# The first layer norm waits for the identity matrix alone, on a semaphore of its own

## The chip, the cores and the metric

The kernel runs on one core of a Trainium2 chip. The metric is the device time of one execution in microseconds: 2970.39 us, the median of three runs (2967.32 to 2973.62).

## The reference, cut to what matters

Two decoder layers, pre-norm, on x of 4 x 1024 x 256, with a context of 4 x 154 x 256:

```python
x = x + L0_attn(layernorm(x))                # 16 heads, causal, keys and values gated by a geometric memory
x = x + L0_xattn(layernorm(x), ctx, ctx)     # rotary cross-attention
x = x + L0_ffn(layernorm(x))                 # ternary weights, depthwise convolution, silu
x = x + L1_attn(layernorm(x))
x = x + L1_xattn(layernorm(x), ctx, ctx)
x = x + L1_ffn(layernorm(x))                 # 16 experts, top 2, and a shared one
```

The change touches only what is done once, ahead of the four batches: the loading of the constants, the first batch's first layer norm, and the preparation of the ternary weights, whose scale is the mean of their absolute values.

## The kernel before, in words

The program is one stream of instructions for each engine, written out by hand, with semaphores between them. A setup runs once; then four trips, one for each batch, run through all the layers; a last part scatters the experts' results.

In the setup SyncE (SP) issues all loads in one order (`setup_sync`): x and the context of batch 0, the identity matrix, w1T and w2T of the feed-forward layer, then the first group of constants (`FIRST`, semaphore `first_constants_loaded`), then a second group of 34 (`constants_loaded`), of which "twice" (L337) is the last. A DMA raises its semaphore by 16 as it lands, and all DMAs of a group raise one semaphore, so a wait for it is a wait for all of them.

VectorE takes statistics of four row tiles (L456, L461), waits for ScalarE's square root (L481 in `root_scalar`, which `norm_scalar` calls), finishes the inverse root (L468 to L471), writes the normed rows (L476), and does the same for four more. TensorE transposes the rows against the identity (L499 in `turn_tensor`) and ScalarE copies the transposed tiles to xT (L506 in `turn_scalar`). VectorE then sums absolute weights (L385); TensorE totals these over the partitions (L348) and folds a bias into an output bias (L360 in `fold_tensor`, here with in_vb and out0); VectorE adds the fold (L366) and quantises the weights (L392 to L395).

ScalarE, behind its last transpose copy, has two sigmoids (L407, L408) and then the issue of one large DMA from its own queue (L410): 12.1 MB of blank rows into the array "sorted", which the experts fill much later. It is waited for at L2265 only.

In trip 0 TensorE goes on with the context's transposes (L2465), the point projections (L1059, L1062) and twelve projections into q, k and the geometric keys (L1048). Ahead of the seventh, in `gated_tensor`, it waits for the second group of constants and folds two more biases (L360 again):

```python
                if n == 6 and m.trip == 0:

                    pe.wait_ge(*at_setup("constants_loaded"))
                    pe.wait_ge(*at("points_copied", NT // 2 - 1))
                    fold_tensor(1, 4)
                    fold_tensor(2, 5)
```

VectorE takes these two folds in at L366, between the norms of the lines and their inverse. The products of the lines are then transposed (L1122), copied (L1196) and scanned (L1318).

Of the kernel before, what the change touches and what calls it, by code (L numbers as in the profile page):

```python
# [53 lines left out]
class Marks:  # L54
# [14 lines left out]
    def up(self, name, *key, by=1):  # L69
        self.count[name] = self.count.get(name, 0) + by  # L70
        self.values[(self.trip, name, *key)] = self.count[name]
        return self.sem(name), by

    def at(self, name, *key):
        return self.sem(name), self.values.get((self.trip, name, *key), 1)
# [48 lines left out]
def widen(ap, n):  # L124
    shape = list(ap.shape)
    shape[-1] = n
    return ap.broadcast_to(shape)
# [113 lines left out]
def build_program(nc, io, known):  # L241
    ctx = ExitStack()
    with ctx:
        out_stored = ctx.enter_context(nc.semaphore("out_stored"))
        m = Marks(nc, ctx, known)
        up, at, at_before, at_setup = m.up, m.at, m.at_before, m.at_setup
# [8 lines left out]
        resident = {}  # L255
# [3 lines left out]
        ident = resident["ident"]  # L259
# [27 lines left out]
        def load_next(b, tag):  # L287

            for i0 in (0, NT // 2):
                nc.sync.dma_start(x_next[:, i0:i0 + NT // 2, :], io["x"][b:b + 1, P * i0:P * (i0 + NT // 2), :].rearrange("b (i p) d -> p (b i) d", p=P)) \  # L290
                    .then_inc(*up(X_LOADED[i0 != 0], tag, by=16))
            for i, n in enumerate(CTX):
                nc.sync.dma_start(ctx_rows[0:n, i:i + 1, :], io["ctx"][b:b + 1, P * i:P * i + n, :].rearrange("b p d -> p b d")) \
                    .then_inc(*up("context_loaded", tag, by=16))
# [3 lines left out]
        def own(ins, *event):  # L298

            name, *key = event or ("dve_step",)  # L300
            ins.then_inc(*up(name, *key))
            dve.wait_ge(m.sem(name), m.count[name])
# [19 lines left out]

        def setup_sync():
            load_next(0, "first")
            nc.sync.dma_start(resident["ident"][:, :], io["r_ident"]).then_inc(*up("first_constants_loaded", by=16))
            nc.sync.dma_start(w1f, io["w1T"]).then_inc(*up("feed_loaded", 0, by=16))
            nc.sync.dma_start(w2f, io["w2T"]).then_inc(*up("feed_loaded", 1, by=16))
            nc.sync.dma_start(tri, io["r_tri"]).then_inc(*up("first_constants_loaded", by=16))
            nc.sync.dma_start(earlier, io["r_earlier"]).then_inc(*up("first_constants_loaded", by=16))
            for name in FIRST[1:]:  # L330
                t = resident[name]
                nc.sync.dma_start(t[tuple(slice(None) for _ in t.shape)], io["r_" + name]).then_inc(*up("first_constants_loaded", by=16))
            for name, t in resident.items():
                if name not in FIRST:
                    nc.sync.dma_start(t[tuple(slice(None) for _ in t.shape)], io["r_" + name]).then_inc(*up("constants_loaded", by=16))

            nc.sync.dma_start(small[:, 520:520 + 2 * NT], io["r_twice"]).then_inc(*up("constants_loaded", by=16))  # L337
# [1 line left out]
        OUT_STORED = 2 * 16  # L339

        def setup_tensor():
            pe.wait_ge(*at("first_constants_loaded"))
            for j in range(NT // 2):
                turn_tensor("first", j)
            for k in range(2):
                pe.wait_ge(*at("turned", "first", k))
                pe.wait_ge(*at("weights_summed", k))
                nc.tensor.matmul(bank(k)[:, 0:1], ones[:, :], small[:, k:k + 1], start=True, stop=True) \  # L348
                    .then_inc(*up("weights_totalled", k))
            pe.wait_ge(*at("turned", "first", 2))  # L350
            fold_tensor(0, 2)


# [3 lines left out]
        def fold_tensor(j, place):  # L357
            bias, w, _ = FOLDED[j]
            for k in range(KD):
                ins = nc.tensor.matmul(bank(place)[:, 0:D], widen(resident[bias][:, k:k + 1], P), resident[w][:, k, :], start=(k == 0), stop=(k == KD - 1))  # L360
            ins.then_inc(*up("biases_folded", j))

        def fold_vector(j, place):
            out = resident[FOLDED[j][2]]
            dve.wait_ge(*at("biases_folded", j))
            nc.vector.tensor_tensor(out[:, :], out[:, :], bank(place)[:, 0:D], ALU.add).then_inc(*up("biases_added", j))  # L366
# [5 lines left out]
        def setup_vector():  # L372
            own(nc.vector.memset(ones[:, :], 1.0))
            nc.vector.memset(rounders[:, 0:1], ROUND)
            nc.vector.memset(rounders[:, 1:2], -ROUND)
            own(nc.vector.memset(rounders[:, 2:3], LN_EPS / 4))
            nc.vector.memset(xT[:, :, 0:1], 0.0)
            dve.wait_ge(*at("x_loaded", "first"))
            dve.wait_ge(*at("second_x_loaded", "first"))
            for i in range(NT):  # L380
                norm_vector("first", i, x_next)
            flat = [w.rearrange("p a b -> p (a b)") for w, _ in both]
            for k in range(2):
                dve.wait_ge(*at("feed_loaded", k))
                nc.vector.tensor_reduce(small[:, k:k + 1], flat[k], AX.X, ALU.add, apply_absolute_value=True) \  # L385
                    .then_inc(*up("weights_summed", k))
            for k in range(2):
                dve.wait_ge(*at("weights_totalled", k))
                own(nc.vector.tensor_scalar(wscale[:, k:k + 1], bank(k)[:, 0:1], 1.0 / (D * HID), 1e-5, ALU.mult, ALU.max), "weights_summed", "mean", k)
            fold_vector(0, 2)  # L390
            for k, (_, wq) in enumerate(both):
                own(nc.vector.reciprocal(small[:, 2 + k:3 + k], wscale[:, k:k + 1]))  # L392
                own(nc.vector.tensor_scalar(flat[k], flat[k], small[:, 2 + k:3 + k], ROUND, ALU.mult, ALU.add))
                own(nc.vector.tensor_scalar(flat[k], flat[k], ROUND, -1.0, ALU.subtract, ALU.max))
                own(nc.vector.tensor_scalar(wq[:, :, :].rearrange("p a b -> p (a b)"), flat[k], 1.0, None, ALU.min))  # L395
            dve.wait_ge(*at("first_constants_loaded"))
            nc.vector.tensor_copy(ident_bf[:, :], ident[:, :])
            nc.vector.tensor_copy(tri_bf[:, :], tri)
            nc.vector.tensor_copy(earlier_bf[:, :], earlier)
            dve.wait_ge(*at("ones_set"))  # L400
            dve.wait_ge(*at("decays"))
            own(nc.vector.tensor_tensor(mem_rows[:, :], small[:, 32:32 + KD], resident["mem_scale_rows"][:, :], ALU.mult))

        def setup_scalar():
            act.wait_ge(*at("first_constants_loaded"))
            norm_scalar("first")
            nc.scalar.activation(decay[0:CR, :], resident["logit_rows"][0:CR, :], ACT.Sigmoid)  # L407
            nc.scalar.activation(small[:, 32:32 + KD], resident["head_logits"][:, :], ACT.Sigmoid).then_inc(*up("decays"))  # L408
            blocks_of = io["sorted"].rearrange("(n p two) c -> p n (two c)", p=P, two=2)
            nc.scalar.dma_start(blocks_of, io["blank"][0].unsqueeze(1).broadcast_to([P, BLOCKS, 2 * WIDTH])).then_inc(*up("blanked", by=16))  # L410
# [26 lines left out]
        def norm_vector(tag, i, rows=None):  # L437
            norm_stats(i, (x if rows is None else rows)[:, i, :])
            if (i + 1) % HT == 0:
                norm_half(tag, i + 1 - HT, rows)  # L440
# [54 lines left out]
        def turn_tensor(tag, j):  # L495
            pe.wait_ge(*normed(tag, 2 * j + 1))
            for a in range(2):
                for k in range(KD):
                    ins = nc.tensor.transpose(turn_bank(tag, j)[:, (2 * a + k) * P:(2 * a + k + 1) * P],  # L499
                                              xn[:, 2 * j + a, k * P:(k + 1) * P], ident[:, :])  # L500
            ins.then_inc(*up("rows_turned", tag, j))
# [521 lines left out]
        def norm_scalar(tag):  # L1023
            for half in range(2):
                root_scalar(tag, half)
                turn_scalar(tag, 2 * half)
                turn_scalar(tag, 2 * half + 1)
# [1540 lines left out]
        def sync_program(b):  # L2568
# [6 lines left out]
            expert_sync(b)  # L2575

        setup_sync()
        setup_tensor()
        setup_scalar()
        setup_vector()  # L2580
        setup_gpsimd()
        for b in range(B):
# [99 lines left out]
```

## Time and profile before

| | |
|---|---|
| median of three runs | 2970.39 us |
| the profiled execution's own time | 2972.45 us |
| its span, first to last instruction | 2971.2 us |
| TensorE busy | 2769.6 us (93%) |
| VectorE busy | 2064.1 us (69%) |
| ScalarE busy | 1736.9 us (58%) |
| GpSimd busy | 579.5 us (20%) |
| mean granted TensorE clock | 0.986 |

All times of rows are microseconds from the first instruction of the profiled execution. PE is TensorE, PEld its weight loads, DVE VectorE, ACT ScalarE, POOL GpSimd; SPq and ACTq are DMA issues of SyncE and ScalarE. "DMA" among the releasers is the landing of a transfer. The shares of the span say little for this change: it lies in the first 3% of the time, and that stretch has limits of its own.

### The profile page before, as it was taken

What the parts mean: (1) busy time and instruction counts of PE and PEld (TensorE: products, weight loads), DVE (VectorE), ACT (ScalarE), POOL (GpSimd) and SP (SyncE); (2) the same over time, 40 slices, a digit from 0 to 9 for tenths busy, and PEclk for the clock granted to TensorE, in tenths of its full rate; (3) what the DMA queues carried; (4) which work ended last, traced back from release to release, by engine and by line L of the source; (5) the groups of instructions that cost most, each with busy time, mean ns of one, the idle gap of its engine ahead of it and who ended that gap; (6) DMA issues with size and microseconds to landing.
All of it is one profiled execution on the core that took longest, in us unless ns stands there. A gap on an engine that the chain in (4) does not pass through costs nothing. (4 is left out here: it accounts for less than half of the span.)

```text
span 2971.2 us, 43096 instructions
## 1 busy us (share of the span) xinstructions
PE 2769.6 (93%) x16020; PEld 1411.5 (48%) x16020; DVE 2064.1 (69%) x4086; ACT 1736.9 (58%) x2517; POOL 579.5 (20%) x1001
## 2 busy tenths in 40 slices
PE   6999999999999999998999998999999998999697
PEld 4545443336545443326645444335654544334586
DVE  6874489857874588866884668884786558884436
ACT  2565665674565665675456565666456565666353
POOL 1221111011421201000432201000332101101265
PEclk9999999999999999999999999999999999999898
DMA  9322112202230202201321201211232301121557
GB/s 304 61 45 38 18 17 38 34 17 72 62 54 16 42 1 43 33 12 51 99 39 28 45 1 33 33 23 45 72 55 36 52 1 33 23 33 59 193 171 242
DMA packets 125941, 168.97 MB, mean 57 GB/s; under 512 B 41230, under 2 KB 65277, under 8 KB 125452
## 3 DMA queue, kind: packets, MB, share of 16 engines
q1 hardware_dynamic: 112116, 136.94, 21.4%
q10 hardware_dynamic: 6032, 12.42, 1.6%
q0 software_dynamic: 7584, 16.87, 1.6%
q8 instruction: 127, 2.08, 0.3%
q14 instruction: 82, 0.67, 0.1%
HBM read 67.51 MB, written 48.99 MB: 39 GB/s over the span
## 5 line engine op out<-in xcount | busy, mean ns | idle before, releaser
L820 DVE TENSOR_REDUCE small<-psum 128x1 f32<-128x512 f32 (+6 forms) x1856 | 1127.5, 655 | 210.1 <-PE psum L670 189.3
L780 ACT ACTIVATE work<-psum 128x1024 f32<-128x1024 f32 (+5 forms) x1024 | 917.0, 935 | 409.5 <-PE psum L700 308.4
L670 PE MATMUL psum<-work 96*128 96x512 bf16 (+4 forms) x2688 | 645.3, 309 | 33.5 <-DVE small L820 17.1
L700 PE MATMUL psum<-work 99*128 99x512 bf16 (+4 forms) x2048 | 562.7, 358 | 16.1 <-ACT work L780 12.4
L734 PE MATMUL psum<-work 128*32 128x512 f32 (+4 forms) x4480 | 508.4, 526 | 1.6 <-ACT work L780 1.4
L670 PEld LDWEIGHTS psum<-work 96*128 96x128 bf16 x2688 | 236.1, 97 | 524.0 <-DVE small L820 327.9
L700 PEld LDWEIGHTS psum<-work 99*128 99x128 bf16 (+1 forms) x2048 | 177.6, 97 | 199.1 <-ACT work L780 67.8
L836 DVE RECIPROCAL small<-psum 128x16 f32<-128x16 f32 x96 | 24.7, 258 | 271.4 <-PE psum L743 271.4
L868 POOL CAST small<-small 128x16 bf16<-128x16 f32 x96 | 18.9, 196 | 941.0 <-issue 567.0
L734 PEld LDWEIGHTS psum<-work 128*32 128x32 f32 (+1 forms) x4480 | 106.6, 108 | 176.6 <-issue 147.2
L1488 PE MATMUL psum<-ident_bf 128*128 128x512 bf16 x656 | 170.5, 382 | 5.0 <-DVE work L1611 4.5
L1048 PE MATMUL psum<-xT,qkv 128*128 128x512 f32 x256 | 114.1, 595 | 5.6 <-ACT xT L506 5.6
L859 POOL TENSOR_SCALAR_AFFINE_SELECT work<-work 128x256 f32<-128x256 f32 x160 | 64.1, 406 | 239.5 <-ACT work L780 237.1
L1048 PE MATMUL psum<-xT,work 128*128 128x512 f32 x256 | 110.5, 592 | 0.0
L2410 POOL DMA_INDIRECT chosen<-work x94 | 92.6, 986 | 62.5 <-DVE work L2385 37.6
L1488 PEld LDWEIGHTS psum<-ident_bf 128*128 128x128 bf16 x656 | 62.7, 98 | 71.2 <-issue 7.9
L2334 PE MATMUL psum<-work 128*128 128x256 f32 x376 | 89.9, 382 | 0.3 <-ACT work L2363 0.3
L499 PE MATMUL psum<-ident,xn 128*128 128x128 f32 x384 | 57.0, 286 | 32.6 <-DVE xn L476 26.5
L793 ACT COPY work<-psum 48x128 bf16<-48x128 bf16 x96 | 24.3, 253 | 107.2 <-PE psum L751 107.0
L2002 PE MATMUL psum<-rounded_work 128*128 128x512 f32 x288 | 79.5, 433 | 4.1 <-issue 3.4
L2379 DVE TENSOR_TENSOR work<-work,psum 128x256 f32<-128x256 f32 x47 | 19.8, 421 | 89.8 <-ACT work L2369 66.9
L506 ACT COPY xT<-psum 128x512 f32<-128x512 f32 x96 | 53.5, 591 | 46.3 <-PE psum L499 45.5
(351 smaller groups left out, 4053.4 us busy)
## 6 DMA issues: line engine op xcount, KB each, us to landing
work<-work SPq DMA_DIRECT2D x640, 96.0 KB, 3.0
sorted<-in_blank ACTq DMA_DIRECT2D x1, 12126.0 KB, 50.9
work<-sorted SPq DMA_DIRECT2D x47, 258.0 KB, 2.9
rows<-xn SPq DMA_DIRECT2D x16, 512.0 KB, 4.2
work<-rows SPq DMA_DIRECT2D x6, 774.0 KB, 6.9
work<-in_x SPq DMA_DIRECT2D x8, 512.0 KB, 4.3
base<-x SPq DMA_DIRECT2D x6, 512.0 KB, 3.1
work<-in_w_experts SPq DMA_DIRECT2D x2, 1536.0 KB, 12.1
```

Of the source, the lines that this page charges most:

```text
L499: ins = nc.tensor.transpose(turn_bank(tag, j)[:, (2 * a + k) * P:(2 * a + k + 1) * P], xn[:, 2 * j + a, k * P:(k + 1) * P], ident[:, :])
L670: ins = nc.tensor.matmul(dst[:, c * n:(c + 1) * n], A.q_pair[0:ROWS, slot, h, P * i:P * (i + 1)], A.k_of(pair, h)[0:ROWS, s0:s0 + n], star ...
L700: ins = nc.tensor.matmul(dst[0:size, 0:P * many].rearrange("p (i c) -> p i c", c=P), A.k_of(pair, h)[0:MORE_ROWS, P * s:P * s + size], til ...
L734: ins = nc.tensor.matmul(dst, V_head, moving, start=(s == 0), stop=(s == A.ns - 1), skip_group_check=True)
L780: nc.scalar.activation(probs[0:size, n % A.places, :, 0:P * many], banks(2 * (n % 2), 2)[0:size, :, 0:P * many], ACT.Exp, scale=DH ** -0.5 ...
L820: nc.vector.tensor_reduce(tops[:, pair % 2, places[0]:places[-1] + 1:step], src, AX.X, ALU.max) \
L859: nc.gpsimd.affine_select(out=block, in_=block, pattern=[[0, 2], [1, P]], compare_op=ALU.is_ge, fill=0.0, base=0, channel_multiplier=-1).t ...
L1048: ins = nc.tensor.matmul(out, w[:, a, P * k:P * (k + 1)], xT[:, a, 1 + HALF * half:1 + HALF * (half + 1)], start=(a == 0), stop=(a == KD - 1))
L1488: nc.tensor.matmul(bank(place).rearrange("p (a c) -> p a c", c=P), ident_bf[:, :], spread(ident_bf[:, :], 1, 4), start=True, stop=True, sk ...
L2002: ins = nc.tensor.matmul(dst, a_parts[i], b_parts[j], start=start and n == 0, stop=stop and n == 2, skip_group_check=True)
L2334: ins = nc.tensor.matmul(bank(2 + n % 2)[:, BLOCK * part:BLOCK * (part + 1)], weights[:, D * part + P * k:D * part + P * (k + 1)], block_x ...
L2410: ins = nc.gpsimd.indirect_dma_start(out=io["chosen"], out_offset=bass.IndirectOffsetOnAxis(ap=marks_of[:, WIDTH * j + D + 1:WIDTH * j + D ...
```

## The change

The identity's load raises a semaphore `ident_loaded` instead of the first group's. TensorE waits for it, and not for the whole first group, ahead of the first transposes; ScalarE no longer waits for the first group ahead of the first norm. The waits for the group are put where its other members are read: on TensorE ahead of the first fold, on ScalarE ahead of the sigmoids; VectorE has both. VectorE's wait ahead of the first weight sum is now for both loads of weights, which share one semaphore. No other instruction is added, removed or reordered within its engine.

```diff
         def setup_sync():
             load_next(0, "first")
-            nc.sync.dma_start(resident["ident"][:, :], io["r_ident"]).then_inc(*up("first_constants_loaded", by=16))
+            nc.sync.dma_start(resident["ident"][:, :], io["r_ident"]).then_inc(*up("ident_loaded", by=16))
...
         def setup_tensor():
-            pe.wait_ge(*at("first_constants_loaded"))
+            pe.wait_ge(*at("ident_loaded"))
             for j in range(NT // 2):
                 turn_tensor("first", j)
...
             pe.wait_ge(*at("turned", "first", 2))
+            pe.wait_ge(*at("first_constants_loaded"))
             fold_tensor(0, 2)
...
             for k in range(2):
-                dve.wait_ge(*at("feed_loaded", k))
+                dve.wait_ge(*at("feed_loaded", 1))
                 nc.vector.tensor_reduce(small[:, k:k + 1], flat[k], AX.X, ALU.add, apply_absolute_value=True) \
                     .then_inc(*up("weights_summed", k))
...
+            dve.wait_ge(*at("ident_loaded"))
             dve.wait_ge(*at("first_constants_loaded"))
             nc.vector.tensor_copy(ident_bf[:, :], ident[:, :])
...
         def setup_scalar():
+            norm_scalar("first")
             act.wait_ge(*at("first_constants_loaded"))
-            norm_scalar("first")
             nc.scalar.activation(decay[0:CR, :], resident["logit_rows"][0:CR, :], ACT.Sigmoid)
```

## Rows read from the trace of the kernel before

**Rows 1.** Waits, 0 to 100 us: engine line waited for: us, times, longest.

```profile
DVE small L468 <- ACT small L481: 12.6, 2, 12.2
```

**Rows 2.** Order of time, 0 to 48 us: start, us, operation [idle before].

```profile
2.88 0.36 SPq L325 DMA_DIRECT2D ident<-in_r_ident  x1
...
3.76 0.43 SPq L327 DMA_DIRECT2D work<-in_w2T  x1
...
8.58 1.28 ACT L481 ACT_TABLE_LOAD   x1 [8.58 <-DVE small L461]
...
20.38 0.30 ACT L481 ACTIVATE small<-small,rounders 128x4 f32<-128x4 f32 x1 [10.52 <-DMA out_b<-in_r_out_b]
...
27.53 4.48 DVE L385 TENSOR_REDUCE small<-work 128x1 f32<-128x2048 f32 x2
...
29.04 0.67 ACTq L410 DMA_DIRECT2D sorted<-in_blank  x1
...
30.59 0.47 SPq L337 DMA_DIRECT2D small<-in_r_twice  x1
...
32.57 2.05 PE L360 MATMUL psum<-out,in_vb 128*128 128x256 f32 x4
```

**Rows 3.** Order of time, 56 to 78 us.

```profile
56.75 0.19 PEld L360 LDWEIGHTS psum<-cross_o,cross_vb 128*128 128x128 f32 x1 [0.24 <-issue]
...
57.17 1.03 PE L360 MATMUL psum<-cross_o,cross_vb 128*128 128x256 f32 x4
...
58.24 0.42 DVE L366 TENSOR_TENSOR cross_ob<-cross_ob,psum 128x256 f32<-128x256 f32 x1
...
74.77 2.29 DVE L1318 TENSOR_TENSOR_SCAN work<-decay,work 112x1024 f32<-112x1024 f32 x1 [1.53 <-ACT work L1196]
```

**Rows 4.** DMA issues, 0 to 80 us: tiles, queue, KB each, us to landing.

```profile
sorted<-in_blank ACTq DMA_DIRECT2D x1, 12126.0 KB, 50.9
...
work<-in_w2T SPq DMA_DIRECT2D x1, 1024.0 KB, 8.0
...
ident<-in_r_ident SPq DMA_DIRECT2D x1, 64.0 KB, 4.0
...
small<-in_r_twice SPq DMA_DIRECT2D x1, 8.0 KB, 10.8
```

**Rows 5.** DMA queues: packets, MB, share of engines; 31-32 us, then 33-34 us.

```profile
q10 hardware_dynamic: 35, 0.07, 20.7%
...
q10 hardware_dynamic: 108, 0.22, 75.2%
...
q1 hardware_dynamic: 8, 0.01, 4.3%
```

**Rows 6.** DMA packets and q1, 22.95 to 42 us.

```profile
DMA packets 5022, 6.17 MB, mean 324 GB/s; under 512 B 2110, under 2 KB 2494, under 8 KB 5022
...
q1 hardware_dynamic: 3797, 3.65, 59.1%
```

**Rows 7.** DMA queues, 34.5 to 36.5 us, then 37 to 38.5 us.

```profile
q10 hardware_dynamic: 200, 0.41, 54.1%
...
q1 hardware_dynamic: 189, 0.36, 48.7%
...
q10 hardware_dynamic: 200, 0.41, 76.1%
...
q1 hardware_dynamic: 149, 0.07, 18.6%
```

**Rows 8.** DMA queue q10 alone, 45 to 75 us.

```profile
q10 hardware_dynamic: 3959, 8.17, 105.7%
```

**Rows 9.** Stretches: us, busy PE, PEld, DVE, ACT, POOL, granted clock, DMA, GB/s.

```profile
47.00:72.00 25.00, 25.00 (x70) 12.95 (x69) 24.06 (x38) 10.55 (x17) 0.00 (x0) 1.00 1.06 274
...
2788.00:2805.00 17.00, 0.16 (x1) 0.19 (x2) 0.00 (x0) 0.00 (x0) 9.80 (x10) 0.51 0.86 296
...
2805.00:2808.50 3.50, 3.25 (x12) 2.58 (x12) 0.00 (x0) 2.82 (x5) 0.00 (x0) 0.50 1.01 353
```

## The prediction

> **What bounds the kernel now.** I began with the waits of the first 100 us, because the change touches only the setup, and then read that stretch in order of time. VectorE stands for 12.2 us behind one ScalarE instruction, the square root of the first norm (L481) [rows 1]. The order of time shows its pieces: ScalarE loads the function's table at 8.58 us, right behind VectorE's variance, is done with that at 9.86 us, and starts the square root only at 20.38 us, behind the landing of a DMA, out_b [rows 2]. That is the last of the first constants, none of which the norm reads. What follows is one chain with hardly any slack: norm, transposes, weight sums, projections. TensorE is busy for all 25 us from 47 to 72 us [rows 9], and when it goes on to the products of the lines (L1122, copied at L1196), VectorE has already stood idle for 1.53 us for them, at 74.77 us [rows 3]. So in this stretch a delay or a gain of TensorE reaches the end. The chain that ended last can't confirm it, as it doesn't reach back to the setup; behind 75 us I see no wait that would take up more than a fraction of a us, so I pass shifts on at full size.
>
> The second thing to see is the DMA engines. SP's queue (q1) carries the constants; ScalarE's (q10) carries one transfer, the 12.1 MB blank that ScalarE issues at 29.04 us, behind its last transpose copy, and which lands 50.9 us later [rows 2, 4]. The engines are full the whole time. TensorE waits for the second group of constants ahead of L360 (cross_o), which starts at 56.75 us [rows 3]; their last landing is the table "twice", issued at 30.59 us and landed 10.8 us later, at 41.4 us [rows 2, 4]. That wait costs nothing today, with 15.3 us in hand.
>
> **The change part by part.**
> *The wait ahead of the norm.* The square root goes from 20.38 to 9.86 us, the end of its table load: 10.52 us earlier. The variance is there before that. For the transposes, a us or two behind the square root, the identity is next: issued at 2.88 us and landed 4.0 us later, at 6.9 us [rows 2, 4], so it is there too.
>
> *Waits moved back.* TensorE meets the first constants ahead of L360 (in_vb), at 32.57 - 10.52 = 22.0 us, past their landing at 20.4: nothing. VectorE waits for both feed weights ahead of the first sum; w2T lands at 3.76 + 8.0 = 11.8 us and the sum would start at 27.53 - 10.52 = 17.0 us: nothing [rows 2, 4]. Its added wait for the identity is met long before. ScalarE comes to its moved wait at 29.04 - 10.52 = 18.5 us and stands until 20.4 us; queued behind are two sigmoids, which only VectorE's last setup instruction (L402) and then L1318 read, and the issue of the blank. For the norm's chain this costs nothing. Were that all, the sum would be -10.5 us.
>
> *The blank, moved with ScalarE.* It is issued at about 20.4 instead of 29.04 us, 8.6 us earlier, in the middle of SP's loads. Its first packets came about 2.5 us after issue (35 from 31 to 32 us, against 108 in a full us [rows 5]), so from 22.9 us on both queues share the engines. From 22.95 us q1 still has 3797 packets, 3.65 MB, to start [rows 6]; today it moves most of them alone. The price depends on how the engines share. Where both were busy from 34.5 to 36.5 us, q1 started 189 packets and q10 200, one for one, at 95 a us; from 37 to 38.5 us, with mostly small constants (149 packets with 0.07 MB), it was 149 in 1.5 us, 99 a us [rows 7]. Small packets gain nothing by being small: 2110 of all packets of the stretch are under 512 B [rows 6], and each seems to wait for one of the blank. So 3797 / 99 = 38.4 us, and the second group lands at 22.95 + 38.4 = 61.3 us. Bounds: at the pace of q10 alone, 3959 / 30 = 132 a us [rows 8], one for one gives 28.8 us and 51.7; at 94.5 a us, 63.1. I take 99, from the stretch with the small packets, as most of what remains is a mix of both kinds.
>
> The Trainium skill ("DMA: Bandwidth & Descriptors", section "Queues, rings and completion order") says that each DMA engine takes turns between queues a packet at a time, where such a packet is a bundle of some 9 to 17 descriptors. The equal counts of rows 7 agree with turns, but not with which side has the larger bundle; if the blank has, the second group lands later than the sum above says, and that is the late rival below.
>
> *What that does.* TensorE comes to L360 at 56.75 - 10.52 = 46.2 us and now waits to 61.3 us: 15 us. Nothing covers this: behind it in TensorE's queue stand six of the twelve projections, and VectorE stands at L366, which started at 58.24 us, right behind the fold [rows 3], with ScalarE behind the projections. L360 starts 61.3 - 56.75 = 4.5 us later than today.
>
> *The clock after the wait.* TensorE idled from 2788 to 2805 us; the granted clock was half there (1.2 of 2.4 GHz), and stayed half from 2805 to 2808.5 us, with TensorE busy, before it rose [rows 9]. I expect the same behind a wait of 15 us. The two folds then cost 2 x 2.05 us, as a fold at the start took, instead of 2 x 1.03 us [rows 2, 3]: 2.0 us more. From below it is zero (clock kept), from above 3.5 us, as if the clock stayed half for twice the 3.5 us of [rows 9].
>
> *Sum.* -10.5 + 15.0 + 2.0 = +6.5 us. Against the profiled execution's 2972.45 us (its span of 2971.2 and 1.25 around it) that is 2979; that execution lies 2.06 us above the median, so for the median 2970.39 + 6.5 = 2977 us.
>
> **The rivals.**
> *Sharing by time or bytes.* If the engines give each queue half of their time, the constants need not wait: what q1 has left is 59.1% of 19.05 us, 11.3 us of all engines [rows 6]; doubled, 22.5 us, so 45.5, and with the last packets' way to the landing some 47 us. TensorE then waits under 1 us and the full gain stays: about 2961 us. For it: in rows 7 the time shares at 2 KB are near half and half. Against it: in 37 to 38.5 us the shares are 76% and 19% with q1 still queued. It decides from a landing ahead of some 50 us. 0.12.
>
> *Blank first.* If the blank takes more than its turn, the constants come last. For it: from 33 to 34 us q1 started 8 packets against 108, though three constants had been issued [rows 5]. All transfers together end at 29.04 + 50.9 = 79.9 us in either order, so the landing is at most about 79 us: +22 and +2, 2994 us. Cases between (landing past 66 us) count here: 2982 to 2994. 0.11.
>
> *The change doesn't move the norm*, because another wait ends where this one did: then the blank stays too, 2970 us. Nothing in rows 1 or 2 names one; 0.02.
>
> **How the numbers follow.** The forecast, a landing from about 51 to 66 us, holds 0.75: a landing at 56.75 us breaks even without the clock's cost, one at 54.7 us with it, so this case runs from -4 to +11 us, 2967 to 2982, with 2977 where the sum puts it. For the range I go to 2965 below (a landing near 50 us), which leaves most of the sharing rival out, and to 2987 above, about half of the late cases. A measurement of this kernel can tell about 0.2%, 5.9 us, from no change. Slower by more than that needs a landing past about 60.7 us: half of the forecast and all late cases, 0.37 + 0.11 = 0.48. Faster needs one ahead of some 50 us: 0.12. The rest, 0.40, is within.
>
> **What would show it.** Right: the square root at 9.9 us behind its table load; the blank's issue at 20.4 us; TensorE at L360 (cross_o) behind a DMA of the second group, for 10 us or more; "twice" landing near 61 us; q1 and q10 with equal counts of packets from 23 to 55 us; folds of 2 us rather than 1 us behind the wait; the blank's end still near 79 us. Wrong: a wait ahead of L360 of under 2 us (then q1 keeps its pace beside the blank, and the time is near 2961 us), or a wait that ends past 66 us. The sum also fails if something behind 75 us takes up the shift, so that L1122 moves and the end doesn't.

## The result, and the profile after

| | before | after |
|---|---|---|
| median | 2970.47 us (7 runs, 2967.32 to 2974.43) | 2978.62 us (7 runs, 2975.83 to 2984.92) |
| the profiled execution's own time | 2972.45 us | 2978.36 us |
| its span | 2971.2 us | 2977.1 us |
| mean granted TensorE clock | 0.986 | 0.984 |

The ratio is 1.0027, with a 95% interval of 1.0018 to 1.0036: the change makes the kernel slower by 0.27%, 8.15 us, where 6.5 us were forecast. The norm does run 11.7 us earlier, and yet the scan of the products of the lines is 8.7 us late.

The order of time of the kernel after, 0 to 48 us (start, us, operation, idle before and its releaser), answers to [rows 2]; lines of the program have moved by one or two:

```profile
0.81 1.28 ACT L483 ACT_TABLE_LOAD   x1 [0.81 <-PEq L2672]
...
8.68 0.30 ACT L483 ACTIVATE small<-small,rounders 128x4 f32<-128x4 f32 x1 [6.59 <-DVE small L463]
...
20.74 0.70 ACTq L412 DMA_DIRECT2D sorted<-in_blank  x1
...
20.86 2.05 PE L361 MATMUL psum<-out,in_vb 128*128 128x256 f32 x4
...
32.44 3.75 SPq L335 DMA_DIRECT2D wide_qb<-in_r_wide_qb  x1
...
44.05 3.86 SPq L337 DMA_DIRECT2D small<-in_r_twice  x1
```

The square root is at 8.68 us and not at 20.38, and the first fold is at 20.86 us and not at 32.57: 11.7 us each. But the blank is issued at 20.74 us and not at 29.04, and SP issues "twice" at 44.05 us and not at 30.59.

The same view, 60 to 85 us, answers to [rows 3]:

```profile
64.07 2.07 PE L361 MATMUL psum<-cross_o,cross_vb 128*128 128x256 f32 x4 [17.88 <-DMA small<-in_r_twice]
...
65.93 1.81 PE L361 MATMUL psum<-out,second_vb 128*128 128x256 f32 x4
66.18 0.42 DVE L367 TENSOR_TENSOR cross_ob<-cross_ob,psum 128x256 f32<-128x256 f32 x1 [19.51 <-PE psum L361]
...
67.58 3.60 PE L1050 MATMUL psum<-xT,qkv 128*128 128x512 f32 x8
...
83.45 2.29 DVE L1320 TENSOR_TENSOR_SCAN work<-decay,work 112x1024 f32<-112x1024 f32 x1 [1.54 <-ACT work L1198]
```

TensorE stands for 17.9 us, from 46.2 to 64.07 us, behind the landing of "twice"; the fold comes 6.9 us later than at 57.17 us, VectorE stands behind it for 19.5 us, and the scan is 8.7 us late, 83.45 for 74.77 us, with the same 1.5 us of slack in front of it. The DMA issues of the kernel after, 0 to 90 us, beside [rows 4] (tiles, queue, KB, us to landing):

```profile
sorted<-in_blank ACTq DMA_DIRECT2D x1, 12126.0 KB, 57.3
...
small<-in_r_twice SPq DMA_DIRECT2D x1, 8.0 KB, 20.0
```

The blank still ends close to where it did, at 20.7 + 57.3 = 78 us (before 79.9). All the bytes are done at about the same time; what has changed is who gets them first.

### The profile page after: what moved, and what is told of

It is laid out like the page before. It is cut to its first block and busy times, and to the rows that moved or that the text cites. A ratio compares the mean times of both kernels' runs of the same rounds, so it can differ in the third digit from the quotient of the medians.

```text
span 2977.1 us, 43096 instructions
## 1 busy us (share of the span) xinstructions
PE 2769.8 (93%) x16020; PEld 1411.1 (47%) x16020; DVE 2064.2 (69%) x4086; ACT 1737.0 (58%) x2517; POOL 583.1 (20%) x1001
## 5 line engine op out<-in xcount | busy, mean ns | idle before, releaser
L672 PE MATMUL psum<-work 96*128 96x512 bf16 (+4 forms) x2688 | 643.9, 308 | 33.1 <-DVE small L822 17.3
L672 PEld LDWEIGHTS psum<-work 96*128 96x128 bf16 x2688 | 234.8, 97 | 522.9 <-DVE small L822 328.6
L795 ACT COPY work<-psum 48x128 bf16<-48x128 bf16 x96 | 24.3, 253 | 104.4 <-PE psum L753 104.1
L1050 PEld LDWEIGHTS psum<-xT,qkv 128*128 128x128 f32 x256 | 47.8, 190 | 62.8 <-issue 55.2
## 6 DMA issues: line engine op xcount, KB each, us to landing
sorted<-in_blank ACTq DMA_DIRECT2D x1, 12126.0 KB, 57.3
```

The source lines that it names most:

```text
L672: ins = nc.tensor.matmul(dst[:, c * n:(c + 1) * n], A.q_pair[0:ROWS, slot, h, P * i:P * (i + 1)], A.k_of(pair, h)[0:ROWS, s0:s0 + n], star ...
L1050: ins = nc.tensor.matmul(out, w[:, a, P * k:P * (k + 1)], xT[:, a, 1 + HALF * half:1 + HALF * (half + 1)], start=(a == 0), stop=(a == KD - 1))
```

## The experiments

The theory is the prediction's: the blank, issued earlier, takes turns with the second group of constants, TensorE waits for these, and its clock falls meanwhile. Against it stood that the moved waits themselves do the harm, that engines share by time and not by packet, and that slow folds come from DMA traffic and not from the clock.

**The blank back at 29 us.**

```diff
         def setup_scalar():
             norm_scalar("first")
...
-            nc.scalar.dma_start(blocks_of, io["blank"][0]...).then_inc(*up("blanked", by=16))
...
         def gated_scalar():
             for j in range(NT // 2):
...
                 nc.scalar.copy(lines[...], bank(4 + j)).then_inc(*up("points_copied", j))
+                if m.trip == 0 and j == 0:
...
+                    nc.scalar.dma_start(blocks_of, io["blank"][0]...).then_inc(*up("blanked", by=16))
```

> The changed kernel, with the blank issued behind ScalarE's first copy of points, near 29 us, where it was before the change; everything else stays. Theory (the earlier blank slows the second group of constants, and TensorE waits for these): the table twice lands near 41.4 us again, TensorE waits under 1 us ahead of the fold with cross_o, and the full gain of the earlier norm (11.7 us by the changed kernel's trace, 10.5 by the prediction) is left: 2958.8 to 2961 us. Rival (the loss comes from the moved waits or from the order of instructions they bring, not from the blank): the time stays near 2978 us.

Measured: 2956.60 us (5 runs), ratio to before 0.9953, interval 0.9939 to 0.9966: 13.75 us faster than before, and 22 us faster than the kernel after. Its order of time, 28 to 50 us:

```profile
28.56 0.70 ACTq L1149 DMA_DIRECT2D sorted<-in_blank  x1
...
31.56 0.84 SPq L337 DMA_DIRECT2D small<-in_r_twice  x1
...
45.47 0.19 PEld L361 LDWEIGHTS psum<-cross_o,cross_vb 128*128 128x128 f32 x1 [0.24 <-issue]
45.89 1.03 PE L361 MATMUL psum<-cross_o,cross_vb 128*128 128x256 f32 x4
```

"Twice", landed 12.1 us after its issue, is there at 43.7 us, and TensorE passes its wait without stopping, 11.3 us earlier than before the change. The whole loss hangs on when the blank is issued. The time is 2.2 us below the range that was expected; the scan comes 11.3 us earlier than before the change (63.49 for 74.77 us), and the interval reaches from 10.1 to 18.1 us, so the runs don't show more than the norm's gain. This version beats both kernels.

**The blank early, and nothing else.** The kernel before, with the blank ahead of the norm:

```diff
         def setup_scalar():
             act.wait_ge(*at("first_constants_loaded"))
...
+            nc.scalar.dma_start(blocks_of, io["blank"][0]...).then_inc(*up("blanked", by=16))
             norm_scalar("first")
...
-            nc.scalar.dma_start(blocks_of, io["blank"][0]...).then_inc(*up("blanked", by=16))
```

> The kernel before, with one edit: ScalarE issues the blank right behind its wait for the first constants, at 20.4 us, ahead of the first norm, which stays where it was. Theory: twice lands near 64 us as in the changed kernel, the fold with cross_o starts there and not at 57.2 us, 6.9 us late, and half clock behind the wait adds 1.8 us or less, as the wait is only some 7 us long: 2977 to 2979 us. Rival (the blank is harmless, the loss comes from the moved waits): 2970 us.

Measured: 2975.28 us (11 runs), ratio 1.0014, interval 1.0004 to 1.0025. Slower, as the theory says, by 4.9 us (the interval reaches from 1.2 to 7.4) where 7 to 9 were expected. The order of time shows the same wait, shorter, as TensorE comes later:

```profile
20.23 0.69 ACTq L407 DMA_DIRECT2D sorted<-in_blank  x1
...
62.56 1.76 PE L360 MATMUL psum<-cross_o,cross_vb 128*128 128x256 f32 x4 [3.34 <-DMA small<-in_r_twice]
...
64.11 1.91 PE L360 MATMUL psum<-out,second_vb 128*128 128x256 f32 x4
...
81.95 2.29 DVE L1318 TENSOR_TENSOR_SCAN work<-decay,work 112x1024 f32<-112x1024 f32 x1 [1.75 <-ACT work L1196]
```

With none of the moved waits the early blank alone delays the fold from 57.17 to 62.56 us, and the scan by 7.2 us, which is the size expected. "Twice" landed 1.5 us sooner than in the kernel after, which accounts for a part of what was missing in the time. The edit has a side effect: the square root's table load now stands behind the wait, at 20.96 us, and the root comes 1.9 us later than before. TensorE is there at 59.2 us all the same, ahead of the landing, so this doesn't move the fold.

**The folds' constants loaded first, the blank left early.**

```diff
+        FOLDS = ("cross_vb", "cross_o", "cross_ob", "second_vb", "out1", "out1_b")
...
+            for name in FOLDS:
+                nc.sync.dma_start(resident[name][...], io["r_" + name]).then_inc(*up("folds_loaded", by=16))
             for name, t in resident.items():
-                if name not in FIRST:
+                if name not in FIRST + FOLDS:
...
-                    pe.wait_ge(*at_setup("constants_loaded"))
+                    pe.wait_ge(*at_setup("folds_loaded"))
```

> The changed kernel, early blank included, with the six constants of the two folds (0.77 MB) loaded right behind the first group under a semaphore of their own, and TensorE waiting for that one ahead of the fold. Theory: they land near 24 to 27 us, ahead of the blank's first packets or soon after, TensorE doesn't wait, and the gain of the norm is left whole: 2958.8 to 2961 us; the rest of the second group may land as late as 64 us with nobody waiting for it. Rival (the early blank hurts more than this one wait, by a later wait for constants or by the transfers of the first attention): a new wait behind 60 us, 2965 us or more.

Measured: 2958.92 us (5 runs), ratio 0.9961, interval 0.9948 to 0.9975. The order of time, 12 to 50 us, with the blank at its early place and the fold without a wait:

```profile
19.77 0.67 ACTq L416 DMA_DIRECT2D sorted<-in_blank  x1
...
42.46 1.59 SPq L341 DMA_DIRECT2D small<-in_r_twice  x1
...
46.24 0.19 PEld L365 LDWEIGHTS psum<-cross_o,cross_vb 128*128 128x128 f32 x1 [0.24 <-issue]
46.67 1.03 PE L365 MATMUL psum<-cross_o,cross_vb 128*128 128x256 f32 x4
```

"Twice" is still as late as 42.46 + 17.7 = 60 us, and nobody minds: from 44 to 130 us no engine waits for a DMA for more than 0.6 us, as before the change. So the early blank harms through this one wait, and these runs show no other.

**The blank in pieces of half the size.**

```diff
-            blocks_of = io["sorted"].rearrange("(n p two) c -> p n (two c)", p=P, two=2)
-            nc.scalar.dma_start(blocks_of, io["blank"][0].unsqueeze(1).broadcast_to([P, BLOCKS, 2 * WIDTH]))...
+            blocks_of = io["sorted"].rearrange("(n p) c -> p n c", p=P)
+            nc.scalar.dma_start(blocks_of, io["blank"][0][:, 0:WIDTH].unsqueeze(1).broadcast_to([P, 2 * BLOCKS, WIDTH]))...
```

> The changed kernel, with the same 12.4 MB of blank written in 12032 packets of 1032 bytes and not in 6016 of 2064. It tells how the engines share between the two queues. If they take turns packet by packet, a constants' packet stands behind half as many bytes: twice lands near 52 to 55 us instead of 64, and the time falls by about 10 us, to 2967 to 2970 us. If each queue has its share of time or bytes, or a bundle of bytes, the landing stays near 64 us and the time at 2978 us.

Measured: the fold at 56.11 us, 8 us earlier than in the kernel after, which is the direction of the theory of turns and nearly its size (it put the landing at 52 to 55 us); shares of time or bytes would have left it at 64. But the time is 2976.12 us (10 runs), ratio 1.0018, interval 1.0009 to 1.0028: only 2.5 us less, not 10. The scan, the waits from 50 to 120 us, the blank's issue and its queue from 60 to 75 us (packets, MB, share of the engines) show where the rest went:

```profile
75.34 2.29 DVE L1320 TENSOR_TENSOR_SCAN work<-decay,work 112x1024 f32<-112x1024 f32 x1 [1.54 <-ACT work L1198]
```

```profile
PE psum L361 <- DMA small<-in_r_twice: 10.3, 1, 10.3
...
PE psum L672 <- DMA work<-work: 4.7, 1, 4.7
```

```profile
sorted<-in_blank ACTq DMA_DIRECT2D x1, 12126.0 KB, 85.1
...
q10 hardware_dynamic: 2406, 2.48, 107.6%
```

The scan is only 0.6 us later than before the change, so up to there the gain is as expected. Then TensorE stands for 4.7 us at L672 for the first attention's loads. They share the engines with a blank that now lasts to 106 us, and from 80 to 110 us take 5.0 us from issue to landing, 3.0 before the change; 0.6 + 4.7 us is nearly the 5.8 us by which this kernel is slower than the one before. The same bytes in twice the packets take 85.1 us instead of 57.3: with the queue alone, a packet of 1032 bytes started 160 times a us, one of 2064 bytes 132 times [rows 8], so halving the packet gained little in packets and lost much in bytes. That cost of small packets I had left out.

**TensorE kept busy during its wait.** First with 38 matmuls, then with 17:

```diff
+                    pe.wait_ge(*at("points_copied", NT // 2 - 1))
+                    for _ in range(17):
+                        nc.tensor.matmul(bank(6), ident[:, :], xT[:, 0, 1:1 + HALF], start=True, stop=True)
                     pe.wait_ge(*at_setup("constants_loaded"))
-                    pe.wait_ge(*at("points_copied", NT // 2 - 1))
```

> The changed kernel, with 38 matmuls added on TensorE between its sixth projection and the wait for the second group of constants; they write a bank that nobody reads and fill some 16 of the 18 us of the wait. Theory (TensorE's clock falls to half during the wait and costs 1.8 us behind it): the two folds take 1.03 us each again and not 2.07 and 1.81, from the first fold to the next projection 1.7 us pass and not 3.5, and the shift against the kernel before, behind the folds, is that of the landing of twice alone. In the time that is 1.8 us or 0.06% less than the changed kernel, under what the rounds can tell, so the profile decides. Rival (the folds are slow because the DMA engines write into the on-chip memory at the same time): the folds stay at 2 us.

Measured: 2997.24 us (4 runs), ratio 1.0086, interval 1.0070 to 1.0103: my size was wrong. Each added matmul stands in the trace as two records and takes 0.86 us, so 38 took 32.8 us and pushed the fold to 79.2 us. The folds took 1.03 us, but the blank had ended by then (at 77.5 us), so this run doesn't separate the clock from the traffic.

> The changed kernel with 17 added matmuls in the wait instead of 38: one of them took 0.86 us and not the 0.43 assumed, so 17 fill about 14.7 us and end near 61 us, ahead of the landing of twice near 62 to 64 us and while the blank is still written. Clock theory: the granted clock stays full through the wait, the two folds start at the landing and take 1.03 us each, and from the first fold to the next projection 1.7 us pass. Rival (the folds are slow because the blank is moving): 2.07 and 1.81 us again, 3.5 us to the next projection. The time of one run is 2975 to 2980 us by either and tells nothing.

Measured, in a single execution: TensorE, and the scan on VectorE, in order of time, 40 to 85 us:

```profile
46.96 14.76 PE L1079 MATMUL psum<-xT,ident 128*128 128x512 f32 x34
63.73 1.13 PE L361 MATMUL psum<-cross_o,cross_vb 128*128 128x256 f32 x4 [2.01 <-DMA small<-in_r_twice]
64.70 1.03 PE L361 MATMUL psum<-out,second_vb 128*128 128x256 f32 x4
65.56 3.60 PE L1050 MATMUL psum<-xT,qkv 128*128 128x512 f32 x8
...
81.43 2.29 DVE L1322 TENSOR_TENSOR_SCAN work<-decay,work 112x1024 f32<-112x1024 f32 x1 [1.54 <-ACT work L1200]
```

From the first fold to the next projection 1.8 us pass, against 3.5 us in the kernel after, with the blank still moving. The granted clock tells the same; stretches of the kernel after, then of this one (us, busy PE, PEld, DVE, ACT, POOL, granted clock, DMA share, GB/s):

```profile
50.00:60.00 10.00, 0.00 (x0) 0.00 (x0) 0.00 (x0) 0.00 (x0) 0.00 (x0) 0.52 1.08 303
60.00:70.00 10.00, 5.93 (x14) 4.00 (x15) 2.60 (x4) 0.50 (x1) 0.00 (x0) 0.62 1.07 279
64.00:67.50 3.50, 3.43 (x8) 2.81 (x9) 0.42 (x1) 0.00 (x0) 0.00 (x0) 0.50 1.07 275
```

```profile
50.00:60.00 10.00, 10.00 (x25) 4.48 (x24) 0.00 (x0) 0.00 (x0) 0.00 (x0) 1.00 1.08 297
60.00:70.00 10.00, 7.99 (x24) 4.08 (x23) 4.49 (x8) 1.37 (x2) 0.00 (x0) 1.00 1.05 298
```

So the slow folds are the clock's, at half (1.2 GHz) in the later part of the wait and in the 3.5 us behind it (granted clock 0.50), and not the traffic's: with TensorE kept busy the granted clock stays at 1.00 while the DMA engines are as full as before. The Trainium skill says the same of its cause ("TensorE: Matmul & The Clock Gate", section "Part 1: The HAM clock gate (the "warmup" mystery)"): the throttled state is the resting one, and work releases it. The time of this one execution, 2985.34 us, is above all seven of the kernel after (at most 2984.92). The matmuls' stretch isn't what makes it so: the scan comes at 81.43 us, 2.0 us earlier than in the kernel after, and in the trace the excess builds up in steps from 200 us to the end. It is a single run, and the cause of these steps stays open.

**Half of the change: TensorE's wait put back.**

```diff
             pe.wait_ge(*at("ident_loaded"))
+            pe.wait_ge(*at("first_constants_loaded"))
             for j in range(NT // 2):
                 turn_tensor("first", j)
```

> Half of the change: ScalarE's norm no longer waits for the first constants, but TensorE waits for them again ahead of the first transposes. Theory: the transposes go at 20.7 us, back to back, as all rows are normed by then; ScalarE's last copy and with it the blank come near 25.6 us instead of 20.7, the second group of constants lands near 48 us, and TensorE gets to the fold with cross_o at about 51 us, 5 to 6 us earlier than before the change, without a wait: 2964 to 2966 us, less than with the whole change. Rival (any issue of the blank ahead of 29 us costs more than the norm gives): TensorE waits ahead of the fold, and the time is 2970 us or more.

Measured: 2972.83 us (10 runs), ratio 1.0002, interval 0.9992 to 1.0012: no change that these runs can tell, where 5 to 6 us of gain were expected, and no wait ahead of the fold with cross_o either, so the rival's reason is wrong too. The order of time:

```profile
20.61 1.94 PE L502 MATMUL psum<-ident,xn 128*128 128x128 f32 x8 [20.61 <-DMA out_b<-in_r_out_b]
21.73 0.59 ACT L509 COPY xT<-psum 128x512 f32<-128x512 f32 x1 [13.04 <-PE psum L502]
22.59 0.59 ACT L509 COPY xT<-psum 128x512 f32<-128x512 f32 x1 [0.27 <-PE psum L502]
23.07 0.30 ACT L484 ACTIVATE small<-small,rounders 128x4 f32<-128x4 f32 x1
```

I had all rows normed by 20.6 us. But ScalarE's second square root (23.07 us) is queued behind its copies of the first transposes, so the second half of the norm waits for TensorE, and the step is worth the 1.8 us of the first transposes alone (20.61 for 22.42 us), of which 1.0 us is left at the scan, 73.79 us. Without TensorE's moved wait the gain is gone; the other half of the change was not run by itself.

## Why the prediction was right, and which terms were off

*The norm* was mis-sized: 10.52 us were forecast, from the end of the table load at 9.86 us, and it is 11.7 us. Of the two waits ahead of the square root one is gone, and the table load now runs at 0.81 us, ahead of everything; the square root follows the variance at 8.68 us. About 11 us of the 11.7 reach TensorE's wait, which begins at 46.2 us; with the blank back at 29 us, where TensorE doesn't stop, the fold goes 11.3 us earlier than before the change. The miss doesn't reach the sum: TensorE waits for the landing in any case, so the -10.5 and the +15.0 make up the landing less 56.75 us, whatever the norm gains.

*Waits moved back at no cost*: right. The fold with in_vb follows at the full 11.7 us, and the sigmoids hold up nobody.

*The share of the engines*: right, and more exactly than the rows before could show. Queues of the kernel after (packets, MB, share of the engines) from 34 to 36 us, and from 24 to 56 us:

```profile
q10 hardware_dynamic: 306, 0.63, 95.9%
q1 hardware_dynamic: 300, 0.05, 16.1%
...
q10 hardware_dynamic: 3330, 6.87, 71.7%
q1 hardware_dynamic: 3336, 3.27, 35.3%
```

3330 against 3336 in 32 us: one for one, whatever the size; 300 packets with 0.05 MB stood behind 306 with 0.63 MB. At that the rival of sharing by time or bytes falls, and the blank doesn't go first either. The rule of turns that the prediction cites from the Trainium skill ("DMA: Bandwidth & Descriptors", section "Queues, rings and completion order") agrees with these rows, if the bundles have equal counts on both sides. How many packets make one, they can't tell. But in the trace of the kernel before the last constants of 64 bytes start evenly, 0.09 us apart, where a packet of the blank takes 0.085 us, so that single packets took turns there. The bundles of 9 to 17 descriptors of which the Trainium skill speaks in that section don't show in this case, and the measurement decides.

*The landing* was mis-sized: 61.3 us forecast, 64.07 measured, past the bounds from the pace (51.7 to 63.1) and inside those of the case (51 to 66). Two errors of opposite sign are in it, and that they nearly cancel is luck. The same view from 22.95 to 56 us, then from 56 to 64 us:

```profile
q1 hardware_dynamic: 3801, 3.63, 37.7%
...
q10 hardware_dynamic: 990, 2.04, 105.7%
q1 hardware_dynamic: 34, 0.05, 2.0%
```

The pace of 99 packets a us was too slow: 3801 packets started in 33 us, 115 a us: 465 of them by 24 us, ahead of the blank's first packet (24.3 us in the trace), and 104 a us from there on, beside the blank. The sum had some 520 left at 56 us; in fact nearly all had started. But then 34 packets take until 62.4 us and the landing comes at 64.05: a few of the constants' packets trail far behind the rest, and a wait for a group is a wait for the last of them. This tail, and the way from the last packet to the landing, the prediction put at nothing, as it divided all packets by one pace. Why these few trail isn't shown; the profile doesn't say which engine a packet ran on. Most of them have 2048 bytes, and these start 0.16 us apart where one takes 0.084, as if one engine alone still had them and took turns with the blank.

*The clock* was right in kind and near in size: 2.0 us forecast, 3.51 - 1.73 = 1.8 us measured between the first fold and the next projection (before, 57.17 to 58.90 us). The run with 17 added matmuls shows the cause. The 2.05 us of the forecast came from a fold near the start, in a stretch for which the profile gives 1.00 as the granted clock (30 to 35 us of the kernel before), so that row alone didn't show a halved clock; behind the wait the folds took 2.07 and 1.81 us at 0.50.

*The sum.* 6.9 us at the fold and 1.8 us of clock make 8.7 us, which the scan shows and which is still 8.15 us in the medians. The forecast of 6.5 us, 2977, lies 1.6 us below the measured median. That slack behind 75 us wouldn't take the shift up was right: late in the first trip VectorE starts to write the same normed rows (L476, L478 after) at 692.20 us before and at 700.63 after, 8.4 us apart, and in this and every experiment that was timed more than once the scan's shift (with the 4.7 us of L672 in the run with small packets) lies within the interval of the measured time. The profiled executions differ by only 5.9 us, because that of the kernel before loses 3.3 to 5.2 us against every other trace between 2000 and 2250 us, far behind the change.

## What to carry to other kernels

Taking a wait away moves everything queued behind it on that engine, DMA issues included: follow each of them to the queue it lands in and ask whose transfer it will now meet. Here a transfer that nobody needed soon, issued from a second queue, took turns packet by packet with the urgent ones, and put off the last of them from 41.4 to 64.05 us; issue it behind them, or load first what the next wait names. Give a wait that sits on the critical path its own small group, as one for many transfers ends with the very last.

## What the runs showed of the hardware that I had not expected

SP itself was held up: with the blank in the other queue, single DMA issues of the second group took up to 3.86 us, for at most 1.38 before, and the last constants' issue slid from 30.59 to 44.05 us. The same blank took 57.3 us in packets of 2064 bytes and 85.1 us in packets of 1032 bytes; with its queue alone it moved 8.17 MB in 30 us [rows 8], 272 GB/s, in the larger ones and 2.48 MB in 15 us, 165 GB/s, in the smaller. And ScalarE's table load, which stood behind the variance while its square root had two waits, ran at 0.81 us once it had one.
